# A convolution block on eight cores: stages of tiles 2 to 6 put in another order on three engines

**Profiler page.** How to read it: one execution, slowest core, us unless ns; L and a number is a source line. 1 busy time by engine, 2 the same in 40 slices (tenths; PEclk the granted TensorE clock), 3 DMA queues, 4 the chain that set the end, 5 groups by cost and what they waited for, 6 DMA issues and landing times.

```text
span 258.8 us, 3624 instructions; the slowest of 8 cores (257.1 to 258.8 us)
## 1 busy us (share of the span) xinstructions
PE 252.2 (97%) x1298; PEld 220.5 (85%) x1298; DVE 221.6 (86%) x342; ACT 177.2 (68%) x265; POOL 16.1 (6%) x21
## 2 busy tenths in 40 slices
PE   7989998999999999999999999999999999999995
PEld 5688998998888888888889888888898888888895
DVE  2559999999899999999799799897996999978332
ACT  4477899869658787697585876975867575656450
POOL 1000000002100101001001001010010010101000
PEclk9999999999999999999999999999999999999999
DMA  7999454022575460561734505106033051454421
GB/s 157 274 325 317 163 158 160 3 78 29 151 152 157 70 208 34 112 199 14 166 130 73 183 1 83 72 6 146 3 55 97 0 80 76 65 153 69 135 89 51
DMA packets 14520, 29.07 MB, mean 112 GB/s; under 512 B 1167, under 2 KB 12295, under 8 KB 14375
## 3 DMA queue, kind: packets, MB, share of 16 engines
q1 hardware_dynamic: 10960, 22.97, 28.1%
q0 software_dynamic: 3264, 5.74, 14.5%
q10 hardware_dynamic: 279, 0.14, 0.2%
HBM read 22.29 MB, written 6.55 MB: 111 GB/s over the span
## 4 chain that ended last, share of the span: by engine, by line
PE 81%; DVE 9%; DMA 4%; issue 3%; ACT 1%; SPq 1%; DVEq 0%; ACTq 0%
PE out_ps L335 38%; PE f_ps L335 26%; PE t_ps L335 10%; PE z_ps L358 7%; DVE acc_sb L837 6%; DMA xw_sb<-in_xw 4%; DVE res_l L809 1%; DVE x_sb L800 1%; DVE w_l L822 0%; ACT acc_sb L600 0%; SPq L284 0%; DVE g_l L844 0%; SPq L283 0%; ACT g_h L603 0%; ACT res_h L573 0%
## 5 line engine op out<-in xcount | busy, mean ns | idle before, releaser
L837 DVE SCALAR_TENSOR_TENSOR acc_sb<-t_sb,vecs,acc_sb 128x480 f32<-128x480 f32 (+1 forms) x224 | 139.4, 685 | 0.0
L616 ACT ACTIVATE g_sb<-f_ps,b 128x480 f32<-128x480 f32 (+1 forms) x56 | 35.7, 640 | 37.2 <-PE f_ps L335 37.1
L851 DVE TENSOR_TENSOR g_l<-g_sb,g_h 128x960 fp32r<-128x960 f32 (+1 forms) x28 | 31.0, 1108 | 17.2 <-ACT g_h L620 17.2
L335 PE MATMUL f_ps<-g_h,w_h 128*128 128x480 f32 (+1 forms) x112 | 42.3, 377 | 0.0
L335 PE MATMUL f_ps<-g_h,w_l 128*128 128x480 f32 (+1 forms) x112 | 41.4, 369 | 0.0
L335 PE MATMUL out_ps<-g_l,w_h 128*128 128x480 f32 (+1 forms) x112 | 41.4, 369 | 0.0
L335 PE MATMUL out_ps<-g_h,w_l 128*128 128x480 f32 (+1 forms) x112 | 41.3, 369 | 0.0
L335 PE MATMUL f_ps<-g_l,w_h 128*128 128x480 f32 (+1 forms) x112 | 41.3, 369 | 0.0
L335 PE MATMUL out_ps<-g_h,w_h 128*128 128x480 f32 (+1 forms) x112 | 41.2, 368 | 0.1
L358 PEld LDWEIGHTS z_ps<-toep_sb,xw_sb 120*128 120x128 f32 (+1 forms) x224 | 27.2, 192 | 2.3 <-issue 0.9
L358 PE MATMUL z_ps<-toep_sb,xw_sb 120*128 120x120 f32 (+1 forms) x224 | 27.7, 275 | 0.9 <-DMA xw_sb<-in_xw 0.6
(11 more groups left out here) (83 smaller groups left out, 351.2 us busy)
## 6 DMA issues: line engine op xcount, KB each, us to landing
xw_sb<-in_xw SPq DMA_DIRECT2D x12, 512.0 KB, 5.2
x_sb<-in_x SPq DMA_DIRECT2D x12, 480.0 KB, 6.0
out<-xres_sb SPq DMA_DIRECT2D x12, 480.0 KB, 3.0
xres_sb<-in_x POOLq DMA_DIRECT2D x11, 480.0 KB, 5.6
t_sb<-in_raw_w SPq DMA_DIRECT2D x1, 1024.0 KB, 14.5
xw_sb<-in_xw SPq DMA_DIRECT2D x2, 320.0 KB, 5.7
x_sb<-in_x SPq DMA_DIRECT2D x2, 320.0 KB, 6.6
g_sb<-in_raw_w SPq DMA_DIRECT2D x2, 256.0 KB, 4.0
```

The lines of the kernel that those rows point to most:

```text
L335: ins = mm(dst, stat[i][a], mov[i][b], start=(first and i == 0 and p == 0), stop=(last and i == n - 1 and p == len(PASSES) - 1))
L616: activation(g2_sb[:, c, 0:npx(t)], f1_ps[c % 2][:, 0:npx(t)], ACT.Gelu, bias=b1[:, c:c + 1]).then_inc(gelu2_done, 1)
L837: stt(a, t1_rows(tiles, k, dh, dw), tap_w(dh, dw, k), a, ALU.mult, ALU.add) \
L851: tt(g2_l[:, two, 0:npx(t)], g2_sb[:, two, 0:npx(t)], g2_h[:, two, 0:npx(t)].bitcast(f32), ALU.subtract).then_inc(g2_l_done, 1)
```

**Old kernel.**

- time, median of 2 runs (lowest, highest): 268.42 us (259.94, 276.9)
- time of the profiled execution: 260.64 us
- its span on the slowest core: 258.8 us
- spans of the eight cores: 257.1 to 258.8 us
- TensorE busy: 252.2 us (97%)
- VectorE busy: 221.6 us (86%)
- ScalarE busy: 177.2 us (68%)
- granted TensorE clock, mean: 1.000
- TensorE idle before an instruction, 0 to 130 us, largest: res_low 1.4 us in 2 waits, GpSimd's memset 1.3, a load 0.6, res2 0.2

**Task.**

```python
inv = jax.lax.rsqrt(bn_var + BN_EPS)
h = (x - bn_mean[None, :, None, None]) * (bn_gamma * inv)[None, :, None, None] + bn_beta[None, :, None, None]
X = jnp.fft.rfft2(h, norm='ortho')
Y = X * (alpha_real + 1j * alpha_imag)
h = jnp.fft.irfft2(Y, s=(H, W), norm='ortho')
res2 = h
t = conv1x1(h, pi_w, pi_b)
y = jax.nn.gelu(dwconv3(t, dw_w, dw_b), approximate=False)
y = conv1x1(y, fpw_w, fpw_b)
y = jax.nn.gelu(conv1x1(y, ffn1_w, ffn1_b), approximate=False)
y = conv1x1(y, ffn2_w, ffn2_b)
h = conv1x1(y, po_w, po_b) + res2
out = conv1x1(h, post_w, post_b)
return out + res
```

**Modification.** On TensorE the bias product moves from before w1 of tile 0 to behind w2 of tile 0 (its waits change with it), t1 of tile 4 moves from behind w1 of tile 1 to between its halves, where z of tile 6 stood, z of tile 6 moves between the halves of w1 of tile 2, and t1 of tile 5 goes ahead of post of tile 2, with all of w1 of tile 2 ahead of both. On ScalarE the affine of tile 4 and the high part of tile 5 come later. On VectorE res2 and the low part of tiles 3 to 6 and the take of the bias stand elsewhere among the taps. No instruction is added or removed.

```diff
--- before.py
+++ after.py
@@ -368,7 +368,7 @@
                     pe.wait_ge(pi_split, 2)
                 if t == 1:
                     pe.wait_ge(b1_taken, 2)
-                if t == 2:
+                if t == 4:
                     pe.wait_ge(b_out_taken, 1)
                 for c in range(KC):
                     if t > 1:
@@ -421,7 +421,7 @@
             def make_b_out():
 
                 pe.wait_ge(p_copied, 1)
-                wait_for(pe, t1_taken, 1, 2 * KC, 2)
+                wait_for(pe, t1_taken, 3, 2 * KC, 2)
                 for o in range(KC):
                     for q in range(KC):
                         last = mm(b_out_ps[:, BIAS_WIDE * o:BIAS_WIDE * (o + 1)], r_p[:, q, o * 128:(o + 1) * 128],
@@ -502,7 +502,6 @@
             z_stage(2, 1, 2)
             make_w2(0)
             make_w2(1)
-            make_b_out()
             z_stage(3, 0, 1)
             w1_stage(0, 0, 3)
             z_stage(3, 1, 2)
@@ -512,17 +511,18 @@
             t1_stage(3)
             post_stage(0)
             w2_stage(0)
+            make_b_out()
             z_stage(5)
             w1_stage(1, 0, 2)
-            z_stage(6)
+            t1_stage(4)
             w1_stage(1, 2, KE)
-            t1_stage(4)
             post_stage(1)
             w2_stage(1)
-            w1_stage(2, 0, 3)
+            w1_stage(2, 0, 2)
+            z_stage(6)
+            w1_stage(2, 2, KE)
+            t1_stage(5)
             post_stage(2)
-            w1_stage(2, 3, KE)
-            t1_stage(5)
             w2_stage(2)
             for n in range(7, TILES + LAST_LAG):
                 t, s, u = n, n - 1, n - FF_LAG
@@ -690,16 +690,15 @@
             copy_w2(1)
             gelu2(0, 0)
             affine(3)
-            affine(4)
             gelu2(0, 1)
             res_high(3)
             take_t1(2)
+            affine(4)
             take_t1(3)
             affine(5)
             gelu1(1)
             res_high(4)
             affine(6)
-            res_high(5)
             gelu2(1, 0)
             gelu2(1, 1)
             take_out(0)
@@ -707,6 +706,7 @@
             affine(7)
             gelu1(2)
             take_out(1)
+            res_high(5)
             gelu2(2, 0)
             gelu2(2, 1)
             res_high(6)
@@ -892,42 +892,42 @@
             taps(0, 0, 8)
             res2(2)
             split_g1(0)
-            take_b_out()
             split_w2(0)
             res_low(2)
             split_w2(1)
             taps(1, 0, 2)
+            res2(3)
+            taps(1, 2, 3)
+            res_low(3)
             split_post()
-            taps(1, 2, 3)
-            res2(3)
-            taps(1, 3, 4)
-            res_low(3)
-            taps(1, 4, 5)
+            taps(1, 3, 5)
             split_g2(0, 0)
-            taps(1, 5, 7)
+            taps(1, 5, 6)
             split_g2(0, 1)
-            taps(1, 7, 8)
+            taps(1, 6, 8)
+            res2(4)
             taps(2, 0, 1)
-            res2(4)
             split_g1(1)
-            res2(5)
-            taps(2, 1, 3)
+            take_b_out()
             res_low(4)
-            res_low(5)
-            taps(2, 3, 6)
+            taps(2, 1, 6)
             split_g2(1, 0)
             taps(2, 6, 7)
             split_g2(1, 1)
             taps(2, 7, 8)
             taps(3, 0, 1)
             split_g1(2)
-            taps(3, 1, 8)
+            res2(5)
+            taps(3, 1, 2)
+            res_low(5)
+            taps(3, 2, 8)
             split_g2(2, 0)
-            res2(6)
             taps(4, 0, 1)
             split_g2(2, 1)
+            res2(6)
+            taps(4, 1, 2)
             res_low(6)
-            taps(4, 1, 3)
+            taps(4, 2, 3)
             split_g1(3)
             taps(4, 3, 8)
             for n in range(7, TILES + LAST_LAG):
```

**After the run.** Slower: a run takes 2.4% more time than it did.

The changed kernel is slower: 267.13 us (median of 11 runs, 266.12 to 280.92) against 260.83 us (median of 10, 259.59 to 276.94) for the kernel before. The ratio is 1.0238, with a 95% interval of 1.0200 to 1.0276; it leaves out disturbed runs, which the two medians contain.

What follows compares the result with a forecast made beforehand. The prediction took TensorE as nearly saturated, so only new or vanished idle time counts. 259.9 us plus 4.4 us for the late t1 of tile 6, first stall included, gave 264.3 us, range 261.5 to 266.8.

Steps and rivals of the forecast that it cites:

- the second wait: Ahead of t1 of tile 6: VectorE's later res2 of tile 6 delays ScalarE's copies; start near 88.7 instead of 84.35, 4.4 us late.
- The small gain: Ahead of t1 of tile 3: 0.7 us idle removed, mostly returning as a wait for VectorE's split of tile 1; 0.2 us gained.
- The first wait: Between w1 and post of tile 1: without t1 of tile 4, TensorE stands about 2.6 us for ScalarE's copy of tile 0's output.
- the first wait lies inside the delay of t1 of tile 6: At t1 of tile 6: the 4.4 us delay already contains the stall of about 2.6 us, which is not added.
- the sum: Whole kernel: 259.9 us plus the 4.4 us delay of t1 of tile 6 gives 264.3 us.
- TensorE is full behind it: Behind t1 of tile 6: TensorE is full to the end, so nothing of the 4.4 us is given back.

**Why the prediction was right in its direction and short in its size.**

**The main cause of the outcome.** The kernel takes 1.0238 times as long because the new order laid bare two chains of ScalarE on a TensorE that has no slack. t1 of tile 4 left the place between w1 and post of tile 1, and TensorE stands 2.5 us there for ScalarE's copy of tile 0's output. VectorE does res2 and the low part of tile 5 late and res2 of tile 6 later still, which holds up ScalarE's take of t1 of tile 5, and TensorE stands 1.9 to 2.2 us ahead of t1 of tile 6. Behind each wait the granted clock halved on some cores, on the slowest one behind both. With t1 of tile 4 at its old place, and with ScalarE's take of t1 of tile 5 put ahead of the high part of tile 6 and the GELU that it follows in both kernels, the kernel took 1.0003 of the time before (0.9979 to 1.0027), although VectorE's new order stayed. That the second wait comes from VectorE's order is read from the chain of waits; no run put VectorE's order back.

**The small gain was forecast rightly.** I expected the 0.7 us ahead of t1 of tile 3 to go and most of it to come back as a wait for VectorE's split of tile 1. The 0.7 us went, and 0.7 us of idle time appeared ahead of w1 of tile 1, which began 0.1 us behind the end of that split. With both costly waits gone (the run at 1.0003) nothing measurable was left of the gain.

**The first wait was forecast rightly.** I read it off the coincidence that t1's 2.61 us had exactly covered the time from w1's last product to ScalarE's copy of tile 0's output. I put the new wait at 2.6 us; it is 2.5 us on all cores. Moved alone in the kernel before, t1 of tile 4 costs 1.0149 (1.0134 to 1.0164).

**The second wait was forecast rightly, its start by luck.** I added up three terms: res2 and the low part of tile 5 (2.4 us), a tap pair and a split ahead of res2 of tile 6 (2.4 us), and 0.6 us from the first wait. t1 of tile 6 was to start near 88.7; it started at 88.67 on the slowest core. By the rows, the two pairs take 2.3 us each and stand where I expected them. But two terms of about 1 us that I had not counted cancel in this number: the execution began 1.14 us earlier, and the slow clock behind the first wait delayed w2 of tile 1, ScalarE's high part of tile 5 and so VectorE, by 0.97 us. On the three cores whose clock had not fallen there, t1 of tile 6 started between 87.75 and 87.96. With ScalarE's take put ahead of the high part of tile 6, the wait vanished and the kernel took 1.0148.

**That the first wait lies inside the delay of t1 of tile 6 held in part.** I did not add the 2.6 us to the sum. The two losses indeed do not add: with t1 of tile 4 put back the kernel is at 1.0133, with the take put first at 1.0148, with neither at 1.0238, not at 1.028. But the first wait also brought a slow clock, and 0.97 us of that reached t1 of tile 6.

**The step that failed: the sum held idle time only.** The forecast was 264.3 us with 266.8 as the upper end; the median measured was 267.13, and the span grew by 6.2 us instead of 4.4. I priced the change at 4.4 us, the delay of t1 of tile 6, and wrote that TensorE is full behind it, as if a full TensorE ran at one speed. On the kernel before, TensorE never stood for longer than 0.8 us behind its first microseconds and its clock was at 1.00 in every stretch, so its rows hold no price for a wait of 2 us. On the slowest core of the changed kernel t1 of tile 6 took 3.91 us instead of 2.62 and the z behind it 2.33 instead of 1.78: 1.84 us more. 88.67 - 84.35 = 4.32, and 4.32 + 1.84 = 6.16, which is the loss in span. Post and w2 of tile 1 took 9.48 instead of 7.82, of which 0.97 reached t1 of tile 6. Small products put into the two waits, with ScalarE's order unchanged, kept the clock at 1.0 on all cores and brought the slowest core from 265.0 to 262.5 us, the ratio from 1.0238 to 1.0179, although TensorE did more work. So of the loss of 6.2 us the clock's share is 2.5 us by the profiled spans and 1.5 us by the ratios, and the rest is the waits'. The forecast of 264.3 us was 1.0169 of the 259.9 us that I started from; the run with these small products, whose clock stayed up, measured 1.0179 (1.0162 to 1.0196).

**The time is the slowest of eight.** With t1 of tile 4 moved alone, three cores kept the clock (260.4 to 260.7 us) and five lost it (261.7 to 262.2) behind one and the same wait of 2.5 us. In every execution recorded of this kernel, and of the changed one, at least one core fell, so a drop that hits a core only sometimes reached the time each time. Of the six shortest executions of the changed kernel (266.12 to 267.13 us) five had a slowest core with a mean clock of 0.986, as here, where the clock fell behind both waits; in the sixth it was 0.994. The Trainium skill, in "TensorE: Matmul & The Clock Gate", section "What's actually happening", says that the clock gate has two states only, full and half rate. The trace of the changed kernel agrees: products of 480 columns begin 0.40 us or 0.22 us apart, and the granted clock averages 0.52 over the slow stretches, with their edges in them.

**What stays open.** What decides which cores fall behind a given wait was not tried. Nor did a run tell apart which of VectorE's moves (res2 and the low part of tile 5, or res2 of tile 6 behind a tap pair and a split) makes how much of the second wait. The kernel before with ScalarE's take put first was not run.

**What to carry to other kernels.**

On an engine that is full, a stage between two dependent stages may be a cover for another engine's chain, although the profile shows no wait there. Before moving it, put the time from the end of the stage ahead to the buffer's release on that other engine beside its length. In this kernel a new wait of some 2 us on TensorE cost the wait plus 1.6 to 1.9 us of slowed work behind it on the cores that fell, and the worst core sets the time. When two moves each open a wait on one chain, take each wait away alone and both together: neither single number shows what a move is worth. And a wait can be taken away on another engine than the one whose order opened it: moving one take of ScalarE forward did it here, with VectorE left as it was.

**What was not expected of the hardware.**

- Waits of 1.9 to 2.5 us of TensorE were enough to halve its clock on some cores and not on others: in the profiled executions, behind 2.5 us on five of eight cores in the changed kernel and in the kernel before with t1 of tile 4 moved alone, and on six of eight with the take put first; behind 2.24 us on three of three and behind 1.91 to 1.93 us on one of five in the changed kernel; behind 2.23 to 2.25 us on two of eight with t1 of tile 4 put back. In the kernel before, whose waits from 20 us on are 0.75 us at most, the mean clock was 0.999 to 1.000 on every core.
- An f32 product of 120 columns is two instructions of 0.11 us in the record (x16 for the 8 products of a z stage), so 22 of them are x44 there and took 4.91 us.
